# State-space layer with routed experts: who makes the last product of the scan, and when GpSimd sends the third chunk's rows

## The diff under test

The last row of C is no longer taken from `c_wide` in unit 63: TensorE spreads it with a selector of its own into the PSUM bank that the drives of unit 62 have left, and VectorE multiplies both halves of unit 63 by it; before, VectorE made half 1 and GpSimd half 0, both from `c_wide`. GpSimd makes the products of units 61 and 62 in two halves, each behind its own scan, and TensorE may add each half alone. The two scatters of the third chunk that stood behind units 60 and 61 on GpSimd move behind the last product, so that all eight stand there. The selector is one more copy on GpSimd at the start.

```diff
+        last_selector = sb("last_selector", [P, P], BF16)
...
+        HALVED = (LAST - 2, LAST - 1)
...
             def add_to_y(U):
                 q = U // D_STATE
-                pe.wait_ge(product_ready, U + 1)
+                if U in HALVED:
+                    pe.wait_ge(half_product_ready, HALVED.index(U) + 1)
+                else:
+                    pe.wait_ge(product_ready, U + 1)
                 i = U % PRODUCTS
                 if q == NQ - 1:
                     for d in range(DT):
+                        if d:
+                            pe.wait_ge(product_ready, U + 1)
...
+            def spread_last_c():
+                pe.wait_ge(selector_ready, 2)
+                pe.wait_ge(drive_ready, LAST)
+                nc.tensor.matmul(psum[:, B_BANK + (LAST + 1) % 2, :], last_selector[:, :], bc_parts[:, (NQ - 1) * CH:NQ * CH],
+                                 start=True, stop=True).then_inc(c_spread, 1)
...
             def add_last():
                 i = LAST % PRODUCTS
                 for d in (1, 0):
-                    if d:
-                        pe.wait_ge(last_product_ready, 1)
-                    else:
-                        pe.wait_ge(product_ready, LAST + 1)
+                    pe.wait_ge(last_product_ready, DT - d)
...
+                if U == LAST:
+                    spread_last_c()
...
+            nc.gpsimd.tensor_copy(last_selector[:, :], pick[:, 2 * D_STATE - 1:2 * D_STATE].to_broadcast([P, P])).then_inc(selector_ready, 1)
...
+                wide = c_wide[:, U % (C_SLOTS * C_PAIR), :]
+                if U in HALVED:
+                    for d in range(DT):
+                        gp.wait_ge(scanned, DT * U + d + 1)
+                        nc.gpsimd.tensor_tensor(product[:, U % PRODUCTS, d, :], state[:, U % RING, d, :], wide,
+                                                ALU.mult).then_inc(product_ready if d else half_product_ready, 1)
+                    return
...
-                multiply(U)
+                if U < LAST:
+                    multiply(U)
...
-                    if n >= PLACE[q] and U < LAST - 1:
+                    if n >= PLACE[q] and q < NQ - 1:
                         scatter_some(q - 1, n - PLACE[q], 1)
...
-            scatter_some(NQ - 2, LAST - 1 - U_PLACE, RUNS // NQ - (LAST - 1 - U_PLACE))
+            scatter_some(NQ - 2, 0, RUNS // NQ)
             scatter_some(NQ - 1, 0, RUNS // NQ)
...
-            U, d = LAST, DT - 1
-            dve.wait_ge(c_loaded[U // C_PAIR % C_SLOTS], 16 * (U // C_PAIR // C_SLOTS + 1))
-            dve.wait_ge(scanned, DT * (U + 1))
-            dve.wait_ge(summed, DT * (U - PRODUCTS + 1))
-            nc.vector.tensor_tensor(product[:, U % PRODUCTS, d, :], state[:, U % RING, d, :], c_wide[:, U % (C_SLOTS * C_PAIR), :],
-                                    ALU.mult).then_inc(last_product_ready, 1)
+            dve.wait_ge(c_spread, 1)
+            dve.wait_ge(scanned, DT * (LAST + 1))
+            dve.wait_ge(summed, DT * (LAST - PRODUCTS + 1))
+            for d in (1, 0):
+                nc.vector.tensor_tensor(product[:, LAST % PRODUCTS, d, :], state[:, LAST % RING, d, :], psum[:, B_BANK + (LAST + 1) % 2, :],
+                                        ALU.mult).then_inc(last_product_ready, 1)
```

More of the change, by code:

```diff
@@ L278, in layer_program @@
         last_product_ready = sem("last_product_ready")
+        half_product_ready = sem("half_product_ready")
+        c_spread = sem("c_spread")
+        HALVED = (LAST - 2, LAST - 1)
         summed = sem("summed")
@@ L1242, in multiply @@
                 gp.wait_ge(c_loaded[i % C_SLOTS], 16 * (i // C_SLOTS + 1))
-                channels = slice(0, DT if U < LAST else DT - 1)
-                gp.wait_ge(scanned, DT * U + channels.stop)
                 if U >= PRODUCTS:
                     gp.wait_ge(summed, DT * (U - PRODUCTS + 1))
-                wide = c_wide[:, U % (C_SLOTS * C_PAIR), :].unsqueeze(1).to_broadcast([P, channels.stop, CH])
-                nc.gpsimd.tensor_tensor(product[:, U % PRODUCTS, channels, :], state[:, U % RING, channels, :], wide, ALU.mult).then_inc(product_ready, 1)
+                wide = c_wide[:, U % (C_SLOTS * C_PAIR), :]
[5 more added lines that the diff above has]
+                    return
+                gp.wait_ge(scanned, DT * (U + 1))
+                nc.gpsimd.tensor_tensor(product[:, U % PRODUCTS, :, :], state[:, U % RING, :, :], wide.unsqueeze(1).to_broadcast([P, DT, CH]),
+                                        ALU.mult).then_inc(product_ready, 1)
             def split_bc(q):
@@ L1331, in _ @@
             EARLY = [D_STATE - n for n in PLACE]
-            U_PLACE = (NQ - 1) * D_STATE + PLACE[NQ - 1]
             for U in range(LAST + 1):
                 q, n = divmod(U, D_STATE)
-                multiply(U)
+                if U < LAST:
+                    multiply(U)
                 if q < NQ - 1:
```

## What the kernel has to compute

```python
x_conv = silu(conv(x_in)); dt = softplus(x_conv @ W_dt + b_dt); Bm, Cm = split(x_conv @ W_x)
def step(h, ins):                      # for every token, batch 2, 1024 tokens
    u_t, dt_t, B_t, C_t = ins
    h = exp(dt_t[:, :, None] * A) * h + (dt_t * u_t)[:, :, None] * B_t[:, None, :]
    return h, einsum('bdn,bn->bd', h, C_t)
y = (y + x_conv * D) * silu(z); x1 = layernorm(x + y @ W_out)
# experts: top 2 of x1 @ w_g, rank within the expert, rows sent to slots by rank,
# gelu(rows @ c_fc) @ c_proj, rows sent back with their weights
out = layernorm(x1 + experts(x1))
```

## Where the time went without the edit

| | |
|---|---|
| time, median of 3 runs | 401.81 us (401.24 to 402.76) |
| the profiled execution's own time | 399.77 us |
| its span | 398.0 us |
| busy: TensorE, VectorE, ScalarE, GpSimd | 71%, 75%, 47%, 67% |
| granted TensorE clock, mean | 0.85 |
| granted TensorE clock, 258 to 262 us / 262 to 277 us | 0.60 / 1.00 |
| VectorE busy, 258 to 266 us | 8.00 of 8.00 us |
| GpSimd idle at the start, before the copy that waits for W_dt | 4.80 us |

### Profiler output for the unedited kernel

How to read it: one execution, slowest core, us unless ns; L and a number is a source line. 1 busy time by engine, 2 the same in 40 slices (tenths; PEclk the granted TensorE clock), 3 DMA queues, 4 the chain that set the end, 5 groups by cost and what they waited for, 6 DMA issues and landing times. The chain is left out here.

```text
span 398.0 us, 4711 instructions
## 1 busy us (share of the span) xinstructions
PE 283.4 (71%) x1399; PEld 198.6 (50%) x1414; DVE 297.9 (75%) x442; ACT 188.8 (47%) x369; POOL 266.6 (67%) x226
## 2 busy tenths in 40 slices
PE   7796698487677757865654799577088999999600
PEld 5345455354564434654533354124087888888500
DVE  3599799989999999979999999996403333333466
ACT  1635776576655595574554254571302222233305
POOL 3606578985878889897889885788540455555732
PEclk9996899969999676969555599989669999999955
DMA  7061068554234454221122231001134443222863
GB/s 218 12 214 52 2 194 250 189 153 151 88 99 119 156 149 127 90 74 53 60 100 73 69 121 57 1 7 35 34 93 121 123 117 119 80 82 74 237 199 118
DMA packets 35784, 42.87 MB, mean 108 GB/s; under 512 B 3862, under 2 KB 26331, under 8 KB 35760
## 3 DMA queue, kind: packets, MB, share of 16 engines
q1 hardware_dynamic: 32336, 37.38, 31.1%
q0 software_dynamic: 2304, 4.24, 3.2%
q10 hardware_dynamic: 1120, 0.97, 0.9%
HBM read 30.11 MB, written 12.79 MB: 108 GB/s over the span
## 5 line engine op out<-in xcount | busy, mean ns | idle before, releaser
L1248 POOL TENSOR_TENSOR product<-state,c_wide 128x1024 f32<-128x1024 f32 x64 | 149.9, 2346 | 51.8 <-DVE state L1457 32.4
L926 ACT ACTIVATE psum<-dt,a_neg 128x512 f32<-128x512 f32 x124 | 85.2, 689 | 100.7 <-DVE state L1457 97.4
L594 PE MATMUL psum<-ident,product 128*128 128x128 f32 x384 | 65.9, 329 | 37.6 <-POOL product L1248 37.2
L594 PEld LDWEIGHTS psum<-ident,product 128*128 128x128 f32 x384 | 55.5, 171 | 54.3 <-POOL product L1248 48.8
L1457 DVE TENSOR_TENSOR_SCAN state<-psum,carry,drive 128x512 f32<-128x512 f32 x64 | 79.8, 1271 | 2.0 <-ACT psum L926 1.8
L1436 DVE TENSOR_TENSOR drive<-dtu,psum 128x1024 f32<-128x1024 f32 x64 | 76.7, 1198 | 4.5 <-PE psum L580 3.5
L1457 DVE TENSOR_TENSOR_SCAN state<-psum,drive 128x512 f32<-128x512 f32 x64 | 75.6, 1210 | 2.9 <-ACT psum L926 2.7
L1369 POOL DMA_INDIRECT result_rows<-state,result_at x30 | 30.3, 1011 | 40.4 <-DVE state L1673 33.1
L1323 POOL DMA_INDIRECT slot_rows<-sent,scatter_at x32 | 32.6, 1020 | 10.4 <-issue 10.4
L796 PE MATMUL psum<-product,fc_sb 128*128 128x320 f32 x128 | 36.1, 435 | 1.1 <-DVE product L1649 1.1
L1646 DVE TENSOR_SCALAR tags<-c_wide 128x10 f32<-128x10 f32 x8 | 1.3, 164 | 43.1 <-PE psum L785 43.1
(11 more groups left out here) (238 smaller groups left out, 433.5 us busy)
## 6 DMA issues: line engine op xcount, KB each, us to landing
c_wide<-c_rows SPq DMA_DIRECT2D x32, 512.0 KB, 4.0
slot_rows<-blank SPq DMA_DIRECT2D x8, 325.0 KB, 4.8
c_wide<-slot_rows SPq DMA_DIRECT2D x8, 325.0 KB, 4.0
result_rows<-zeros SPq DMA_DIRECT2D x8, 256.0 KB, 5.1
late_rows<-zeros SPq DMA_DIRECT2D x8, 256.0 KB, 4.4
fc_sb<-in_c_fc SPq DMA_DIRECT2D x8, 256.0 KB, 4.0
proj_sb<-in_c_proj SPq DMA_DIRECT2D x8, 256.0 KB, 2.8
c_wide<-result_rows SPq DMA_DIRECT2D x8, 256.0 KB, 4.9
```

The costliest lines, as they stand in the source:

```text
L594: last = nc.tensor.matmul(y_part(j, d), product[:, i, d, j * P:(j + 1) * P], ident[:, :], is_transpose=True, start=False, stop=True, skip_ ...
L926: nc.scalar.activation(psum[:, A_BANK + d, :], dt[:, q % 2, d, :], ACT.Exp, scale=a_neg[:, n:n + 1]).then_inc(decay_ready, 1)
L1248: nc.gpsimd.tensor_tensor(product[:, U % PRODUCTS, channels, :], state[:, U % RING, channels, :], wide, ALU.mult).then_inc(product_ready, 1)
```

## Expected

VectorE's unbroken scans up to 271 us, then TensorE's queue, were taken to set the end; savings and additions fell off that path, summing to 0 us with perhaps 0.3 us won: 401.5 us, range 399.9 to 403.2.

## Timing with the edit

Run time stayed within half a per cent, up by 0.42%.

The changed kernel takes 403.25 us (median of 42 runs, 401.16 to 404.77) against 401.39 us for the kernel before (42 runs, 399.40 to 403.92): 1.86 us more, a ratio of 1.0042 with a 95% interval of 1.0030 to 1.0054. It is slower, by a little less than half a per cent: clear of the noise, though small. The profiled execution took 402.75 us, with a span of 401.0 us and a mean granted clock of 0.861.

The account below looks back on a forecast made before the run.

Parts of the forecast that it names:

- the half per cent either way: Whole kernel: time within 0.5% of the kernel before, chance 0.76; faster by more 0.15, slower by more 0.09.
- the sum of 0 us: Whole kernel: the change's effects add to 0 us, with perhaps 0.3 us won from less crowding around the last products.
- TensorE's queue behind the last scan: From 271.07 us TensorE works without a gap: x part 1.00 us, unit 62 1.72 us, unit 63 1.72 us.
- none of the waits that the change shortens ends last: At the end: TensorE waits for the last scan, not a product; 1.3 us saved on unit 63 is off the path.
- The way to the other side: Low clock on 271 to 277 us: 4.4 us of matmuls and projection up to twice as long, near 406 us; slower 0.09.
- the low clock of 258 to 262 us moving over: TensorE's low clock (0.60) at 258 to 262 us moves with its altered rhythm onto 271 to 277 us.
- VectorE's product from PSUM: VectorE, unit 63: half 1 takes 0.69 us instead of 2.02, ready near 271.7 us instead of 273.04.
- the eight scatters end in time: GpSimd, third chunk: eight scatters at 1.28 us each; the last starts near 279.3 us, before the fourth chunk's first at 283.93.
- GpSimd is done with unit 62 near 270 us: GpSimd's unit 62 product comes near 270 us instead of about 271.2; TensorE reaches it at 272.07 in both.
- The selector copy: GpSimd at the start: the extra copy falls into 4.80 us of idle time.

## Review

### Why the prediction was wrong

The main cause of the measured loss: the halved product of unit 61 lets TensorE finish adding that unit to y early, TensorE then stands idle for longer (3.02 us instead of 1.35) until the last scan ends, and its granted clock falls to half for about three microseconds just when its queue alone sets the end. That queue has three steps: the x part of the last chunk's projection, the addition of unit 62's product, and that of unit 63's, behind whose first half VectorE's gate of half 1 starts. With the halving alone undone the kernel took 400.65 us; with three useless matmuls in the gap and all of the change kept, 401.26 us; the changed kernel took 403.25 us and the one before 401.39 us.

The runs side by side, each row with its one trace and its median of 12 to 42 runs; the stretch is from VectorE's first product behind the last scan to the gate of half 1:

| kernel | TensorE idle before the x part, us | stretch, us | median, us |
|---|---|---|---|
| before | 1.35 | 3.90 | 401.39 |
| changed | 3.02 | 5.59 | 403.25 |
| changed, gap filled with 3 matmuls | 0.45 | 3.91 | 401.26 |
| changed, products whole and scatters back | 1.31 | 3.91 | 400.98 |
| changed, only products whole | 1.42 | 3.91 | 400.65 |
| changed, only scatters back | 2.04 | 5.59 | 403.48 |
| before, only 8 of 512 columns of unit 61 added | 2.74 | 6.84 | 404.14 |

- Forecast was 401.5 us with a range up to 403.2; the time was 403.25 us, 0.05 us beyond that, and the loss of 0.42% lies within the half per cent either way that was given a chance of 0.76. So the number was nearly met, but the account behind it was not. The step that failed is the sum of 0 us: it priced TensorE's queue behind the last scan, 1.00 + 1.72 + 1.72 us, as unchanged because its instructions, and its wait for the last scan, were. Two of the three terms grew, to 1.68 and 2.72 us, 1.68 us together. The third did not: its matmuls ran at full clock, 1.13 us from their start to the gate in both kernels. (Only these 1.13 us of it lie ahead of the gate; whole, it takes 1.87 us to the next matmul's start, and not 1.72.) That is the 1.69 us of the stretch and, within the interval of the ratio (1.2 to 2.2 us of 401.39), the whole loss.
- The same mistake in other words: "none of the waits that the change shortens ends last" was true, and I took it for "free". Work that ends earlier off the path leaves the engine idle for longer, and here that engine was TensorE, whose clock in these runs depended on what it had done just before.
- The way to the other side was named rightly, a low clock on the 271 to 277 us stretch. Its size was not: I priced it near 406 us, as if the clock stayed low through the queue and the projection. In the changed kernel it was low for about three of the six microseconds. In the run with 8 columns of unit 61 it read 0.50 for six whole microseconds, and that cost 2.94 us on the stretch.
- Nor was what would bring it on: it was told as the low clock of 258 to 262 us moving over. That did not move (0.61 in the changed kernel's 258 to 262 us); a second fall came. The profile before already showed TensorE going idle for 1.35 us ahead of its critical queue, and the change moved the work ahead of that gap further forward: TensorE took up unit 61 3.2 us before the last scan's end, and 4.8 us before it after the change.
- The trace before even held an example. Its low clock of 258 to 262 us came behind an idle stretch of TensorE of 2.49 us, up to 256.65 us: the clock read 1.00 through the idleness and for the first microsecond of the new work, and 0.56 in the next. Four and a half microseconds earlier it had been idle for 2.41 us, up to 252.17 us, and there the clock held. So the danger could be read before the change was run, but not whether the clock would fall. The two lines of TensorE before the change:

```profile
252.17 1.98 PE L589 MATMUL psum<-product,ident 128*128 128x512 f32 x4 [2.41 <-POOL product L1248]
256.65 1.13 PE L508 MATMUL psum<-x_chan,w_in_sb 128*128 128x512 f32 x2 [2.49 <-ACT z_last L976]
```

- The forecast that VectorE's product from PSUM would take 0.69 us in place of 2.02 us held (1.29 us for two), and so did the claim that this is not on the path: both were done at 273.5 us, and TensorE came to them at 276.65 us. The run with GpSimd's part undone and this part kept is level with before (ratio 1.0000, 0.9976 to 1.0024).
- The forecast that the eight scatters end in time held: the last began at 280.31 us, 6.5 us before the fourth chunk's first. So did, counted from the last scan's end, the one that GpSimd is done with unit 62 near 270 us instead of 271.2: it was done at 271.09 us, 1.0 us before the last scan's end, where before the change it was done 0.3 us after that end; TensorE came to it 1.8 us after the end. It took the halving and the moved scatters together: with either one undone the product was done behind the last scan's end, by 0.6 us (scatters put back) and 0.2 us (products whole).
- The selector copy cost nothing that shows: 0.28 us at 4.58 us, with GpSimd idle for 3.43 us behind it.

The Trainium skill, page "TensorE: Matmul & The Clock Gate", section "What's actually happening", says that a gate halves TensorE's clock according to how busy the engine has recently been, and that the half rate is the state of an idle engine. The traces here agree as to the wait for the last scan: granted clock 0.50 (the lower of its two levels, 1.2 GHz) behind 2.04 to 3.02 us of idleness, 1.00 (2.4 GHz) behind 0.45 to 1.42 us. The length of the gap alone does not settle it, though, as the two gaps of 2.41 us (held) and 2.49 us (fell) in the trace before show. The same section says that the moment of the change varies from run to run. No run here isolates that, so what decides whether a gap of some 2.4 us lowers the clock stays open; the 42 times of the changed kernel spread from 401.16 to 404.77 us, eight of them under 402 us, and whether the clock held in those was not traced. Each kernel was traced once; that the trace stands for most of its runs rests on the medians, which part in the same way: 400.65 to 401.39 us for the four kernels whose trace shows the clock held, 403.25 to 404.14 us for the three where it fell.

### What to carry to other kernels

Before handing work to TensorE earlier, look at what TensorE does next: if the next thing is a wait, and a serial chain on TensorE sets the end behind it, the earlier work only lengthens the wait, and the chain may start at half clock. Read the granted clock of the chain's stretch before and after, in windows of a microsecond, and compare the start-to-start times of identical matmuls. Look also at gaps of like length elsewhere in the trace, and at what the clock did in the microseconds behind them. Where such a gap can't be avoided, a few matmuls into an idle PSUM bank that end just before the wait does can hold the clock; here three of them gave back 2.0 us (403.25 to 401.26), which made the change level with the kernel before and no better.

### What the runs showed of the hardware that was not expected

- Less work was slower: with 1.4 us of TensorE's work left out ahead of the wait, the kernel took 404.14 us instead of 401.39 us.
- Little idleness was enough. With halved products and the scatters put back, TensorE was idle for 2.04 us before the last scan's end and had been busy before that, with small gaps (0.79 and 0.35 us); the clock still fell, and to the same stretch of 5.59 us as behind 3.02 us. Behind 1.42 us it held, and also behind the 2.41 us that ended at 252.17 us in the trace before.
- The fall can come late. Behind the 2.04 and the 3.02 us the clock read 1.00 all through the idle time and dropped only in the first microsecond of the new work, and behind the 2.49 us of the trace before only in the second, so the gap itself looks innocent in the profile. In the run with 8 columns of unit 61 it fell within the idle time, 0.64 in its last whole microsecond.
- VectorE's product of 512 columns with both operands in SBUF took 2.02 us beside GpSimd's products, and 0.65 us (1.29 for two) with one operand in PSUM beside GpSimd's scatters. The run with only the scatters put back tells more: there the first of the two PSUM products began at 272.69 us, while GpSimd was at a product until 273.24 us, and each still took 0.68 us. So a product beside it does not slow the one that reads PSUM; the one with both operands in SBUF was never seen without GpSimd's products beside it. The time was off the path in both kernels.
